# A vision layer with retrieved experts: the expert product of tiles one to four as three fp32r products

**Profiler page.** The page is one execution under the profiler, slowest core; times in us unless marked ns, Lnnn a source line. Parts: engine busy times, 40 slices in busy tenths (PEclk is TensorE's granted clock), DMA queues, the critical chain, the costliest instruction groups (busy, mean ns, idle before and its releaser), DMA issues.

```text
span 248.4 us, 5749 instructions
## 1 busy us (share of the span) xinstructions
PE 224.1 (90%) x2372; PEld 196.9 (79%) x2372; DVE 186.2 (75%) x478; ACT 80.4 (32%) x150; POOL 64.5 (26%) x78
## 2 busy tenths in 40 slices
PE   0897977589887999999999999989999999999995
PEld 0797655478764699999998999868878889888895
DVE  0928379777887449999989999988999888865710
ACT  3801108253466452424234643640000122512000
POOL 5004209114334796416153450050000000000000
DMA  7980000050001318261125340300000000000000
GB/s 243 389 286 3 0 0 1 3 169 23 22 20 39 93 42 269 75 203 51 45 60 194 90 166 3 93 8 3 0 24 0 3 21 3 3 21 3 1 21 16
DMA packets 14810, 16.80 MB, mean 68 GB/s; under 512 B 848, under 2 KB 13248, under 8 KB 14784
## 3 DMA queue, kind: packets, MB, share of 16 engines
q1 hardware_dynamic: 13776, 15.44, 19.4%
q10 hardware_dynamic: 1008, 0.99, 1.3%
HBM read 15.22 MB, written 1.21 MB: 66 GB/s over the span
## 4 chain that ended last, share of the span: by engine, by line
PE 49%; DVE 42%; issue 3%; ACT 2%; ACTq 1%; POOL 1%; DVEq 0%
PE ps L1264 18%; DVE topi L798 5%; PE ps L993 4%; DVE top L795 4%; PE ps L1068 3%; PE ps L1289 3%; PE ps L1266 3%; DVE big L661 3%; PE ps L1267 2%; PE ps L1268 2%; DVE pick L835 2%; PE ps L1235 2%; DVE big L943 2%; PE ps L1141 2%; PE ps L1018 2%
## 5 line engine op out<-in xcount | busy, mean ns | idle before, releaser
L1264 PE MATMUL ps<-ue,big 128*128 128x256 f32 x192 | 44.5, 385 | 1.1 <-DVE big L943 1.1
L1264 PEld LDWEIGHTS ps<-ue,big 128*128 128x128 f32 x192 | 35.5, 190 | 6.3 <-issue 1.5
L1209 PE MATMUL ps<-hn_hi,de_hi 128*128 128x296 f32 x128 | 38.8, 303 | 0.5 <-DVE actT L850 0.5
L1209 PE MATMUL ps<-hn_lo,de_hi 128*128 128x296 f32 x128 | 38.5, 301 | 0.0
L1209 PE MATMUL ps<-hn_hi,de_lo 128*128 128x296 f32 x128 | 38.3, 299 | 0.0
L572 ACT ACTIVATE big<-ps 128x592 f32<-128x592 f32 x32 | 21.1, 665 | 39.7 <-PE ps L1209 39.7
L943 DVE TENSOR_TENSOR big<-ps,big 128x1024 f32<-128x1024 f32 (+1 forms) x19 | 22.7, 1197 | 4.9 <-PE ps L1289 3.4
L1209 PEld LDWEIGHTS ps<-hn_hi,de_hi 128*128 128x128 f32 x128 | 24.1, 188 | 2.4 <-issue 1.3
L1209 PEld LDWEIGHTS ps<-hn_hi,de_lo 128*128 128x128 f32 x128 | 24.2, 189 | 0.0
L1209 PEld LDWEIGHTS ps<-hn_lo,de_hi 128*128 128x128 f32 x128 | 24.1, 188 | 0.0
L589 ACT CAST sil_r<-big 128x512 fp32r<-128x512 f32 (+1 forms) x11 | 6.6, 600 | 52.9 <-DVE big L943 52.9
(11 more groups left out here) (153 smaller groups left out, 484.4 us busy)
## 6 DMA issues: line engine op xcount, KB each, us to landing
de<-in_down_t SPq DMA_DIRECT2D x16, 256.0 KB, 2.9
ue<-in_up_e SPq DMA_DIRECT2D x4, 1024.0 KB, 5.8
big<-in_patches SPq DMA_DIRECT2D x6, 296.0 KB, 5.0
big<-in_w_tok ACTq DMA_DIRECT2D x6, 128.0 KB, 5.2
big<-in_w_qkv SPq DMA_DIRECT2D x1, 768.0 KB, 8.4
h_scratch<-big SPq DMA_DIRECT2D x5, 111.0 KB
downT<-in_wdown_t SPq DMA_DIRECT2D x1, 512.0 KB, 8.6
slots<-in_gate_t SPq DMA_DIRECT2D x1, 512.0 KB, 3.9
```

Of the source, the lines that this page charges most:

```text
L1209: last = mm(ps[:, dense_bank(e) + a, 0:HALF], half[:, (e // 2) % SPLITS, k, own], src[:, k, a * HALF:(a + 1) * HALF], start=(n == 0), stop ...
L1264: last = mm(acc, sil[:, e, own], ue[:, e, :], start=False, stop=(e == EX - 1))
```

**Old kernel.**

| what | value |
|---|---|
| time, median of 3 runs (lowest to highest) | 251.95 us (249.94 to 252.15) |
| span of the profiled execution | 248.4 us |
| PE busy | 224.1 us (90%) |
| PEld busy | 196.9 us (79%) |
| DVE busy | 186.2 us (75%) |
| ACT busy | 80.4 us (32%) |
| POOL busy | 64.5 us (26%) |
| plain expert products, L1264 | 192 records, 44.5 us |
| triples of tiles two to four, L1266, L1267, L1268 | 48 records each, 14.0, 13.4 and 13.4 us |

**Task.**

```python
de = down_embed[indices]                                # indices (b, t, 4 heads, 8)
ue = up_embed[indices]
ew = jnp.einsum('btd,bthkd->bthk', hidden_states, de)
ew = jax.nn.silu(ew) * jax.nn.softmax(scores, axis=-1)
experts_states = jnp.einsum('bthk,bthkd->btd', ew, ue)
mlp = jax.nn.silu(hidden_states @ w_gate.T) * (hidden_states @ w_up.T) @ w_down.T
return mlp + experts_states
```

**Change tried.** Experts 16 to 31 of tile one stay plain and go first; experts 0 to 15 of tile one and all experts of tiles two, three and four become triples, in the order of three passes over the experts instead of three products for each. The rests of the up matrix are written over the up matrix itself, all 16 parts by GpSimd, each after the plain products that read it (`pe_raw`). The top parts of the up matrix are 16 casts of ScalarE. VectorE makes the rests of the weights of experts 0 to 15, in tile two those of all 32; GpSimd makes those of experts 16 to 31 in tiles three and four. The parts for the end of tile four fall away.

```diff
--- before.py
+++ after.py
@@ -157,7 +155,8 @@
         kexp = early[:, 0:2 * B * HR * S].rearrange("p (a b h s) -> p a b h s", a=2, b=B, h=HR)
 
 
-        slot_words = max(14 * D, RING * ROUND * 128 // 2)
+        ring_words = RING * ROUND * 128 // 2
+        slot_words = max(14 * D, ring_words + SPLIT_E * 128)
         slots_base = nc.sbuf_base
         slots = sb("slots", [128, slot_words])
         slots_h = slots[:, :].bitcast(F16)
@@ -173,33 +172,26 @@
         vT = slots[:, DC * T:3 * DC * T].rearrange("p (k b two s) -> p k b two s", k=DC, b=B, two=2)
 
 
-        ue_hi = nc.alloc_sbuf_tensor_at("ue_hi", [128, SPLIT_E, D], F32R, offset=dense_base)
-        ue_lo = nc.alloc_sbuf_tensor_at("ue_lo", [128, SPLIT_E, D], F32R, offset=dense_base + 4 * SPLIT_E * D)
-        w_end = nc.alloc_sbuf_tensor_at("w_end", [128, EX - SPLIT_E, Q * valid(TILES - 1)], F32R, offset=dense_base + 4 * 2 * SPLIT_E * D)
-        ue_end = nc.alloc_sbuf_tensor_at("ue_end", [128, EX, D], F32R, offset=ue_base)
+        ue_hi = nc.alloc_sbuf_tensor_at("ue_hi", [128, EX, D], F32R, offset=dense_base)
+        ue_lo = nc.alloc_sbuf_tensor_at("ue_lo", [128, EX, D], F32R, offset=ue_base)
+        first_hi = nc.alloc_sbuf_tensor_at("first_hi", [128, SPLIT_E, 128], F32R, offset=slots_base + 4 * ring_words)
         sil_r = nc.alloc_sbuf_tensor_at("sil_r", [128, EX, T], F32R, offset=big_base)
 
         def w_hi(j):
 
-            at_j = (j - SPLIT_FROM) % 2 * 128
-            return sil_r[:, 0:SPLIT_E, at_j:at_j + Q * valid(j)]
+            if j == 1:
+                return first_hi[:, :, :]
+            return sil_r[:, :, j % 2 * 128:j % 2 * 128 + Q * valid(j)]
 
         def of_round(tile, i):
 
             t0, w = rounds[i][1:]
             return tile.rearrange("p e (q t) -> p e q t", q=Q)[:, :, :, t0:t0 + w]
 
-        def weighted(tile, i):
+        def weighted(tile, i, lo, hi):
 
             j = rounds[i][0]
-            return of_round(tile[:, 0:SPLIT_E, j * 128:j * 128 + Q * valid(j)], i)
-
-        def weighted_end(tile, i):
-
-            return of_round(tile[:, SPLIT_E:EX, (TILES - 1) * 128:T], i)
-
-        ue_hi_end = sil_r[:, SPLIT_E:EX, 0:D]
-        n_end = len(range(0, (TILES - 1) * TT, ROUND))
+            return of_round(tile[:, lo:hi, j * 128:j * 128 + Q * valid(j)], i)
 
         def up_part(tile, c):
 
...
@@ -435,11 +425,21 @@
                 nc.gpsimd.tensor_tensor(de_lo[:, i % SPLITS], de[:, i % 2], de_hi[:, i % SPLITS].bitcast(F32),
                                         ALU.subtract).then_inc(split_ready, 1)
 
-            pool.wait_ge(g_ready, 1)
-            for c in range(POOL_PARTS):
+            for c in range(EX // 2):
+
                 pool.wait_ge(ue_top, c + 1)
+                pool.wait_ge(pe_raw, c // 4 + 1 if c < SPLIT_E // 2 else FIRST + 1 + (c - SPLIT_E // 2) // 4)
                 nc.gpsimd.tensor_tensor(up_part(ue_lo, c), up_part(ue, c), up_part(ue_hi, c).bitcast(F32),
-                                        ALU.subtract).then_inc(ue_pool, 1)
+                                        ALU.subtract).then_inc(ue_rest, 1)
+
+            for i in range(3 * FIRST, len(rounds)):
+
+                pool.wait_ge(w_rest, i - FIRST + 1)
+                if i + 1 < len(rounds):
+                    pool.wait_ge(pe_p, i + 2)
+                nc.gpsimd.tensor_tensor(weighted(sil_r, i, SPLIT_E, EX), weighted(sil, i, SPLIT_E, EX),
+                                        of_round(w_hi(rounds[i][0])[:, SPLIT_E:EX].bitcast(F32), i),
+                                        ALU.subtract).then_inc(w_far, 1)
 
         @block.scalar
         def _(act):
@@ -578,20 +578,20 @@
                     nc.scalar.activation(halves(sg[j % 2]), ps[:, 2:4, 0:HALF], ACT.Silu).then_inc(gate_act, 1)
             act.wait_ge(pe_s, EX)
             act.wait_ge(ld_ue, 16 * 4)
-            for c in range(SPLIT_E // 2):
+            for c in range(EX // 2):
                 nc.scalar.copy(up_part(ue_hi, c), up_part(ue, c)).then_inc(ue_top, 1)
-            act.wait_ge(lg_ready, 2)
-            nc.scalar.activation(ex[:, IC:TILES], ex[:, IC:TILES], ACT.Exp).then_inc(lg_exp, 1)
-            for i in range(SPLIT_FROM * FIRST, len(rounds)):
+                if c == SPLIT_E // 2 - 1:
+                    act.wait_ge(lg_ready, 2)
+                    nc.scalar.activation(ex[:, IC:TILES], ex[:, IC:TILES], ACT.Exp).then_inc(lg_exp, 1)
+            for i in range(FIRST, len(rounds)):
                 j = rounds[i][0]
-                act.wait_ge(pe_out, j - 1)
                 act.wait_ge(g_ready, i + 1)
-                nc.scalar.copy(of_round(w_hi(j), i), weighted(sil, i)).then_inc(w_top, 1)
-                if j == TILES - 1:
-                    nc.scalar.copy(of_round(w_end, i), weighted_end(sil, i)).then_inc(w_end_top, 1)
-                if j == TILES - 2:
-                    for c in range(2 * (i - n_end + FIRST), 2 * (i - n_end + FIRST) + 2):
-                        nc.scalar.copy(up_part(ue_hi_end, c), up_part(ue[:, SPLIT_E:EX, :], c)).then_inc(end_top, 1)
+                if j == 2:
+                    act.wait_ge(pe_raw, FIRST)
+                if j >= 3:
+                    act.wait_ge(pe_out, j - 2)
+                end = SPLIT_E if j == 1 else EX
+                nc.scalar.copy(of_round(w_hi(j), i), weighted(sil, i, 0, end)).then_inc(w_top, 1)
 
         @block.vector
         def _(dve):
@@ -910,8 +910,10 @@
 
             def finish(j):
                 v = valid(j)
-                dve.wait_ge(pe_out, j + 1)
+                if j >= 1:
+                    dve.wait_ge(pe_out, j)
                 if j == 0:
+                    dve.wait_ge(pe_raw, FIRST)
                     dve.wait_ge(ld_res, 16 * TILES)
                 if j >= 2:
                     dve.wait_ge(st_out[j % 2], 16 * (j // 2))
@@ -922,15 +924,11 @@
 
             def weighted_rest(i):
 
-                dve.wait_ge(w_top, i - SPLIT_FROM * FIRST + 1)
-                chain(nc.vector.tensor_tensor(weighted(sil_r, i), weighted(sil, i),
-                                              of_round(w_hi(rounds[i][0]).bitcast(F32), i), ALU.subtract), w_rest)
-
-            def up_rest(c):
-
-                dve.wait_ge(ue_top, c + 1)
-                chain(nc.vector.tensor_tensor(up_part(ue_lo, c), up_part(ue, c), up_part(ue_hi, c).bitcast(F32),
-                                              ALU.subtract), ue_dve)
+                j = rounds[i][0]
+                end = EX if j == 2 else SPLIT_E
+                dve.wait_ge(w_top, i - FIRST + 1)
+                chain(nc.vector.tensor_tensor(weighted(sil_r, i, 0, end), weighted(sil, i, 0, end),
+                                              of_round(w_hi(j)[:, 0:end].bitcast(F32), i), ALU.subtract), w_rest)
 
             for i, (j, t0, w) in enumerate(rounds):
                 dve.wait_ge(pe_p, i + 1)
@@ -943,32 +941,15 @@
                 chain(nc.vector.tensor_tensor(dst, pv, dst, ALU.mult), g_ready)
 
                 last = t0 + w == valid(j)
-                if j >= SPLIT_FROM and last:
-                    weighted_rest(i)
-                if j == TILES - 1:
-                    dve.wait_ge(w_end_top, i - n_end + 1)
-                    chain(nc.vector.tensor_tensor(weighted_end(sil_r, i), weighted_end(sil, i),
-                                                  of_round(w_end.bitcast(F32), i), ALU.subtract), w_end_rest)
                 if i == FIRST - 1:
                     build_slots(RING)
                     build_slots(RING + 1)
                 elif FIRST <= i < len(rounds) - 3:
                     build_slots(i + 3)
-                if j >= SPLIT_FROM and not last:
+                if j >= 1:
                     weighted_rest(i)
-                if FIRST < i <= FIRST + SPLIT_E // 2 - POOL_PARTS:
-                    up_rest(i - FIRST - 1 + POOL_PARTS)
                 if i == 12:
                     weights(IC, TILES, 2)
-                if i == len(rounds) - 1:
-                    for c in range((EX - SPLIT_E) // 2):
-                        if c == 0:
-                            dve.wait_ge(pe_part, 1)
-                        if c == 2:
-                            dve.wait_ge(pe_out, TILES - 1)
-                        dve.wait_ge(end_top, c + 1)
-                        chain(nc.vector.tensor_tensor(up_part(ue_end[:, SPLIT_E:EX, :], c), up_part(ue[:, SPLIT_E:EX, :], c),
-                                                      up_part(ue_hi_end.bitcast(F32), c), ALU.subtract), end_rest)
                 if last and j >= 1:
                     finish(j - 1)
             finish(TILES - 1)
@@ -1235,41 +1216,39 @@
                     mm(ps[0:Q * valid(j), 4 + j % 2, 0:D], actT[:, c, j * 128:j * 128 + Q * valid(j)], downT[:, c, :],
                        start=(c == 0), stop=False)
 
-            def experts(j, lo, hi, n_g):
-
-                v = valid(j)
-                acc = ps[0:Q * v, 4 + j % 2, 0:D]
-                own = slice(j * 128, j * 128 + Q * v)
-                if lo == 0:
```

(70 more changed lines are left out.)

**Outcome.** New time over old: 1.0395, so slower.

| what | before | changed |
|---|---|---|
| time, median (lowest to highest) | 250.94 us (249.56 to 252.15, 4 runs) | 260.61 us (259.10 to 262.14, 4 runs) |
| span of the profiled execution | 248.4 us | 256.7 us |

The ratio is 1.0395, with a 95% interval of 1.0337 to 1.0453: the change made the kernel about 4% slower, 9.7 us by the medians. The runs of one kernel fall into two groups 2 to 3 us apart (249.6 and 249.9 against 252.0 and 252.2 before, 259.1 and 259.3 against 261.9 and 262.1 changed), so a median can lie some us beside what the span of one profiled execution says.

A forecast was written before the change was run, and what follows sets the result against it. From about 165 us TensorE was taken to bound the kernel, VectorE close behind. Saving 3.7 us on TensorE less a 0.8 us stall gave 2.9 us saved, so 249.1 us, range 246.6 to 252.4.

The forecast's parts named there:

- TensorE saves 3.7 us through triples: On TensorE, 48 plain products in tiles one to three become fp32r triples; six blocks of eight save 3.7 us.
- VectorE's own new work makes round fifteen's product start at 214.8 and tile three at 217.2, a stall of TensorE: VectorE's added subtractions, then ScalarE's cast, let tile three start at 217.2; TensorE would be ready at 216.4, stalling 0.8 us.
- the 2.9 us of saving: Whole kernel: 3.7 us saved on TensorE minus its 0.8 us stall ahead of tile three.
- GpSimd's sixteen parts have slack: 21 us of work, about 30 us of room: On GpSimd, sixteen ue_lo parts at 1.29 us make 21 us of work, with about 30 us before the last is wanted.
- The strongest way to the other side: GpSimd delays VectorE a quarter of 1.29 us per subtraction; round fifteen 6 us later, 255.5 us; over 1% slower chance 0.10.
- The 1.29 us: Time assumed for each GpSimd ue_lo subtraction, giving 21 us of work for sixteen.

**Why the prediction was wrong.**

I had forecast 249.1 us, and the changed kernel took 260.61. **The main cause of the slowdown is that GpSimd's sixteen subtractions for the rests of the up matrix hold up the VectorE instructions that run beside them.** In the changed kernel twelve of those instructions lost 11.3 us inside their own busy time; with the sixteen subtractions left out, and as many products on TensorE, the kernel took 248.17 us, 0.75% less than the kernel before instead of 4% more. Eight such subtractions, added to the kernel before with nobody waiting for them, cost 7.1 us back to back and nothing when each ran beside a VectorE product that reads PSUM.

Step by step (a round is one pass of VectorE, begun by its product of 1.23 us from PSUM; round fifteen is the last that tile three's expert product waits for):

- *TensorE saves 3.7 us through triples.* Right: eight triples took 3.00 to 3.02 us at full clock (3.04 in the kernel before), against 3.65 for eight plain products. In the kernel without the subtractions the span fell by 2.4 us although TensorE stood idle for 1.2 us ahead of tile three; together 3.6 us.
- *VectorE's own new work makes round fifteen's product start at 214.8 and tile three at 217.2, a stall of TensorE.* Right in kind and nearly in size, as the kernel without the subtractions shows: 215.30 and 217.66, with ScalarE's cast at 1.05 us and the subtraction over 32 experts at 1.22. The half microsecond more comes from one small instruction of VectorE, L872 on 128x32, which took 0.85 us instead of 0.19 beside GpSimd's first subtraction for tile three. The stall was 1.2 us, not 0.8. So the 2.9 us of saving that the prediction summed up measured 1.9 us by the ratio and 2.4 us by the spans. The forecast counted them down from 251.95 us, where the kernel before has medians of 250.94 and 250.24 us in the later timings.
- *GpSimd's sixteen parts have slack: 21 us of work, about 30 us of room.* This is the step that failed. The slack was there (the two blocks of eight lasted 11.3 and 12.4 us, and the two waits of TensorE between 165 and 230 us, 4.6 and 3.6 us, ended with VectorE and ScalarE, none with GpSimd), but slack was the wrong question. The sum put what these parts cost VectorE at nothing; it measured 11.3 us on VectorE, and the span of the kernel fell by 10.7 us without them.
- *The strongest way to the other side.* The mechanism was named, that GpSimd works beside VectorE where VectorE is almost the limit, but priced by a guess of a quarter of 1.29 us each and given a chance of only 0.10. Measured, it is 11.3 us over sixteen subtractions, 0.71 us each, and between 0.56 and 1.09 us for each of the twelve VectorE instructions that were caught.

The 1.29 us came from three subtractions in the kernel before, which held nothing up. The timeline of that kernel shows beside what they ran:

```profile
159.83 5.21 DVE L943 TENSOR_TENSOR big<-ps,big 128x1024 f32<-128x1024 f32 x4
161.13 3.75 POOL L441 TENSOR_TENSOR ue_lo<-ue,ue_hi 128x512 fp32r<-128x512 f32 x3 [13.37 <-DVE big L943]
```

They ran beside four products that read PSUM (5.21 us for the four, as without them), so they could not show the price. The same trace has the other case too, earlier on:

```profile
94.28 1.33 POOL L435 TENSOR_TENSOR de_lo<-de,de_hi 128x512 fp32r<-128x512 f32 x1
94.37 1.52 DVE L806 TENSOR_TENSOR cand<-top 128x256 f32<-128x256 f32 x1
```

An addition of VectorE that takes 0.42 us in the median of its five takes 1.52 us here. A group with one shape and a maximum far above its median, while another engine works beside it, could have been read before the result.

The Trainium skill, SBUF — State Buffer, section "SBUF: two separate sides", states that VectorE and GpSimd share one pair of ports to SBUF under an exclusive lock, which a VectorE instruction with two SBUF inputs needs against a GpSimd instruction that reads SBUF, and that the one that comes second blocks. The traces agree on who is held: the builds and subtractions with two SBUF inputs went from 0.68 to 1.75 us, the product with one input in PSUM stayed at 1.23. They agree as well that GpSimd is held in turn: its subtraction took 1.42 and 1.55 us on average in the two blocks, 1.27 us with nothing against it.

Was it the clock? TensorE's granted clock fell to a mean of 0.65 between 182 and 190 us, so in part to the lower of its two levels, 1.2 GHz instead of 2.4, after TensorE had stood idle for 4.6 us; and 24 products at tile two's start took 5.39 us instead of 3.00. Its timeline in the changed kernel:

```profile
186.54 6.04 PE L1226 MATMUL ps<-ue,big 128*128 128x256 f32 x16 [4.60 <-DVE big L941]
```

In the changed kernel this cost the end almost nothing. VectorE's last full product before tile three started at 226.07, and by the delay seen without the subtractions (2.36 us from that product's start to the first triple) tile three could not have started ahead of 228.4; it started at 228.51. In the kernel before with eight subtractions added back to back, where VectorE was soon ahead again, nothing hid the lower clock: it made up 2.9 of the 7.2 us.

**What to carry to other kernels.**

Before work moves to an idle GpSimd, ask what VectorE does in that stretch: each instruction that reads both inputs from SBUF may have to wait out a GpSimd instruction, and no row will call it a wait, only a longer duration. If the work must go there, release it behind the VectorE instruction that stands ahead of one with an operand in PSUM, and let it end before the next instruction with both inputs in SBUF begins (here at 173.41 against 173.50 us). Compare minimum, median and maximum of one shape; when an engine's groups grow beside a busy neighbour, suspect the neighbour, and take its work out to see.

**What the runs showed of the hardware.**

- The price does not go by the size of the held instruction. In the changed kernel a VectorE instruction on 128x32 elements took 1.19 us instead of 0.19 beside one GpSimd subtraction, a hold of 1.0 us, where builds on 128x1024 were held 0.95 to 1.09 us. Beside a single subtraction the hold went by how much of that subtraction was left: with 1.14 us left the instruction was held 1.00 us; in the kernel with only the first eight subtractions 0.89 us were left and it was held 0.75; in the kernel without any of the sixteen 0.80 us were left and it was held 0.66; and the addition at 94.37 us in the kernel before had 1.24 us left and was held 1.10. The rows of the changed kernel, GpSimd and VectorE:

```profile
216.16 1.26 POOL L440 TENSOR_TENSOR sil_r<-big,sil_r 128x512 fp32r<-128x512 f32 x1 [11.00 <-PE ps L1268]
```

```profile
216.28 1.19 DVE L872 SCALAR_TENSOR_TENSOR ex<-ex,den 128x32 f32<-128x32 f32 x1
```

- Inside a block the two engines took turns: VectorE's held builds and subtractions on 128x512 and more began 1.6 to 1.8 us apart, and GpSimd's eight took 11.33 and 12.42 us, 1.42 and 1.55 us each instead of 1.27.
- A wait of TensorE is paid twice where nothing hides the second part. After 4.4 to 4.6 us idle, its next 16 records of plain products took 6.04 us in the changed kernel, where VectorE was late anyway, 6.43 us with only the first eight subtractions and 6.54 us in the kernel before with eight added, instead of 3.65, and the granted clock was 0.65 to 0.75 from 182 to 190 us.
